# Unrolling two attention layers so that one block's attention and the previous block's MLP share one instruction stream, with six modulations computed inside the first attention

### Which function is being tuned?

```python
mod = jax.nn.silu(condition) @ Wada + bada
sh_a, sc_a, gt_a, sh_m, sc_m, gt_m = jnp.split(mod, 6, axis=1)
xn = _layernorm(x, g1, be1)
xm = xn * (1.0 + sc_a[:, None, :]) + sh_a[:, None, :]
x = x + gt_a[:, None, :] * _attention(xm, Wqkv, Wproj, bproj)
xn = _layernorm(x, g2, be2)
xm = xn * (1.0 + sc_m[:, None, :]) + sh_m[:, None, :]
h = jax.nn.gelu(xm @ W1 + b1, approximate=False)
x = x + gt_m[:, None, :] * (h @ W2 + b2)
```

### What was edited?

The loops of both attention layers are unrolled into six steps, i from -1 to 4. Step i runs the attention of block i, the MLP of block i - 1 and the first norm of block i + 1 in one fixed order per engine; step -1 has only a norm, step 0 only attention and a norm, step 4 only an MLP. The order of each engine's work within a step is the list in `attention_steps`. Drains between dependent DVE instructions become semaphores, norms act on both channel halves in one instruction, and the MLP's hidden tensor and the next block's norm move to other regions. Score products use two PSUM banks instead of four, up-projections three. Modulation 0 alone comes ahead of the first norm; modulation 1 lies in step -1, and modulations 2 to 7 are spread over step 0 of layer 0. The input loads are reordered and given separate semaphores. The exponentials of the state-space decay rates move from the head to step 1.

```diff
-def attention_steps():
-    pe = ["k0", "k1", "q0", "q1", "v0", "score0", "v1"] + [f"score{p}" for p in range(1, PAIRS)]
-    act = ["k0", "k1", "q0", "q1", "v0", "v1", "exp0"]
-    dve = ["sub0"]
-    pool = [f"kbd{p}" for p in range(PAIRS)] + [f"norm{p}" for p in range(PAIRS)]
-    for p in range(PAIRS):
-        pe += [f"tr{p}"] + (["next_mean"] if p == PAIRS - 1 else []) + [f"av{p}"]
-        act += ([f"exp{p + 1}"] if p + 1 < PAIRS else []) + [f"pt{p}", f"o{p}"]
-        dve += ([f"sub{p + 1}"] if p + 1 < PAIRS else []) + [f"inverse{p}"]
-    pe += ["proj0", "proj1", "next_var", "ln2_mean", "ln2_var"]
-    dve += ["next_centred", "x0", "x1"] + DVE_NORMS
-    act += ACT_NORMS
-    pe += [f"up{j}" for j in range(MLP // P)] + ["down0", "down1"]
-    act += [f"gelu{j}" for j in range(MLP // P)]
-    dve += ["end0", "end1"]
+
+def attention_steps(gated):
+    pe, act, dve, pool = [], [], [], []
+    for i in range(-1, NBLK + 1):
+        now, mlp, nxt = 0 <= i < NBLK, i >= 1, i < NBLK - 1
+
+        def add(to, when, *names):
+            to += [f"{n}@{i}" for n in names] if when else []
+
+        def sums(name):
+            return [n for c in range(KC) for n in ([f"{name}{c}_gated"] if gated else []) + [f"{name}{c}"]]
+
+        def sub(k):
+            return f"seen{k}", f"max{k}", f"sub{k}"
+
+        def normalise(k):
+            return f"total{k}", f"inverse{k}"
+
+        add(pe, now, "k0", "k1")
+        add(pe, mlp, "ln2_mean")
+        add(pe, now, "q0", "q1")
+        add(pe, nxt, "next_mean")
+        add(pe, mlp, "ln2_var")
+        add(pe, now, "v0", "score0", "v1")
+        add(pe, nxt, "next_var")
+        add(pe, now, "score1")
+        add(pe, mlp, "up0", "up1", "up2", "up3")
+        add(pe, now, "score2", "tr0")
+        add(pe, mlp, "up4")
+        add(pe, now, "av0")
+        add(pe, mlp, "up5", "up6", "up7")
+        add(pe, now, "score3", "tr1", "av1", "tr2")
+        add(pe, mlp, "down0")
+        add(pe, now, "av2", "tr3", "av3")
+        add(pe, mlp, "down1")
+        add(pe, now, "proj0", "proj1")
+
+        add(act, now, "k0", "k1")
+        add(act, mlp, "ln2_square")
+        add(act, now, "q0", "q1")
+        add(act, nxt, "next_square")
+        add(act, mlp, "ln2_var", "ln2_rstd")
+        add(act, now, "v0", "v1")
+        add(act, nxt, "next_var", "next_rstd")
+        add(act, now, "exp0")
+        add(act, mlp, *(f"gelu{j}" for j in range(4)))
+        add(act, now, "exp1", "pt0")
+        add(act, mlp, *(f"gelu{j}" for j in range(4, 8)))
+        add(act, now, "exp2", "o0", "pt1", "exp3", "o1", "pt2", "o2", "pt3", "o3")
+
+        add(dve, mlp, *sums("x"), "ln2_centred")
+        add(dve, nxt, "next_centred")
+        add(dve, mlp, "ln2_scaled")
+        add(dve, nxt, "next_scaled")
+        add(dve, mlp, "ln2_normed", "ln2_h")
+        add(dve, now, *sub(0), *normalise(0))
+        add(dve, nxt, "next_normed", "next_h")
+        add(dve, now, *sub(1), *sub(2), *normalise(1), *normalise(2), *sub(3), *normalise(3))
+        add(dve, mlp, *sums("end"))
+
+        add(pool, now, "kbd0", "kbd1", "kbd2", "norm0", "kbd3", "norm1", "norm2", "norm3")
     return pe, act, dve, pool
...
-        G = region(WORK, 14336, MLP // P, T)
+        G = region(WC, 11264, MLP // P, T)
...
-        NEXT_A = (region(WORK, 3072, KC, T), region(WORK, 4096, KC, T), region(WORK, 5120, T))
+        NEXT_A = (region(WORK, 9216, KC, T), region(WORK, 10240, KC, T), region(WORK, 20992, T))
...
+            ada("L0_cond_w_adaln1")
+            x_block(0)
+            for i, n in ((1, "wk"), (0, "wq"), (2, "wv"), (3, "wo")):
+                load(WQKVO[:, :, i * D:(i + 1) * D], a[f"L0_cond_{n}"].rearrange(kp, p=P), dma_qkv)
             load(IDENT[:, :], a["ident"], dma_small)
             load(HMASK[:, :], a["head_mask"], dma_small)
+            ada("L0_cond_w_adaln2")
+            x_block(1)
             mask = a["mask"].rearrange("(p r) m -> r p m", r=2)
             for r in range(2):
                 load(KEYU8[64 * r:64 * r + 64, :, :],
-                     mask[r].unsqueeze(0).broadcast_to([64, BATCH // 2, SEQ]), dma_small)
-            load(A1[:, :, :], a["L1_cond_A_log"].rearrange(kp, p=P), dma_small)
+                     mask[r].unsqueeze(0).broadcast_to([64, BATCH // 2, SEQ]), dma_mask)
+            for name in ADA:
+                if not name.startswith("L0"):
+                    ada(name)
+            load(W1A, a["L0_cond_w1"].rearrange(kp, p=P), dma_mlp0)
+            load(W2A, a["L0_cond_w2"].rearrange(kp, p=P), dma_mlp0)
+            for b in range(2, NBLK):
+                x_block(b)
...
+                def claim(bank, *readers):
+
+                    for semaphore, count in reader.get(bank, ()):
+                        pe.wait_ge(semaphore, count)
+                    reader[bank] = readers
+
+                def site_sums(s, bank):
+
+                    site = SITES[s]
+                    claim(bank, (mods_done, s + 1))
+                    pe.wait_ge(dma_ada[site["w"]], 16)
+                    for kind, first in enumerate((site["scale"], site["shift"], site["gate"])):
+                        if first is None:
+                            continue
+                        for c in range(KC):
+                            o = (kind * KC + c) * BATCH
+                            for k in range(KC):
+                                last = nc.tensor.matmul(
+                                    PS[:, bank, o:o + BATCH], ADA[site["w"]][:, k, (first + c) * P:(first + c + 1) * P],
+                                    (CSILU if site["silu"] else COND)[:, k, :], start=(k == 0), stop=(k == KC - 1))
+                    last.then_inc(mods_psum, 1)
...
+                    def others(s):
+                        if l == 0 and i == 0:
+                            site_sums(s, (7, 6, 5)[s % 3])
+
...
+                        average("next_mean", 6, by("dve", "next_centred"), X[:, :, n])
+                    if l == 0 and i < 0:
+                        site_sums(1, 1)
...
+                    if l == 0 and i == 0:
+                        pe.wait_ge(cond_silu_ready, 1)
+                    others(2)
+                    if now:
+                        score(1)
+                    others(3)
+                    if mlp:
+                        up(0, 1, 2, 3)
+                    if now:
+                        score(2)
+                        turn(0)
+                    others(4)
+                    if mlp:
+                        up(4)
+                    if now:
+                        attend(0)
+                    if mlp:
+                        up(5, 6, 7)
+                    if now:
+                        score(3)
+                        turn(1)
+                    others(5)
+                    if mlp:
+                        down(0, 0)
+                    if now:
+                        attend(1)
+                        turn(2)
+                    others(6)
+                    if mlp:
+                        down(0, 1)
+                    if now:
+                        attend(2)
+                        turn(3)
+                    others(7)
+                    if mlp:
+                        down(1, 0)
+                    if now:
+                        attend(3)
+                    if mlp:
+                        down(1, 1)
+                    if now:
+                        for c, bank in enumerate((7, 3)):
                             o = 3 * D + c * P
-                            linear(f"proj{c}", PS[:, c, :], [WQKVO[:, k, o:o + P] for k in range(KC)],
-                                   [AO[:, k, :] for k in range(KC)], KC)
-                        norms(6, 2, "x")
-                        for j in range(MLP // P):
-                            linear(f"up{j}", PS[:, (4 + j) % 8, :],
-                                   [W1A[:, k, j * P:(j + 1) * P] for k in range(KC)], h2, KC,
-                                   (lambda k: after("dve", f"ln2_h{k}")) if j == 0 else None)
-                        last = [None] * KC
-                        for k in range(MLP // P):
...
+                    def gelus(*chunks):
+                        tables(GELU)
+                        for j in chunks:
+                            made("pe", f"up{j}")
+                            f(G[:, j, :], PS[:, (6, 7, 5)[j % 3], :], ACT.Gelu,
+                              bias=vec(cfg["b1"], j)).then_inc(done(f"gelu{j}"), 1)
                         tables(EXP_LN)
...
+                def site_made(s, bank):
+
+                    s_, b_ = SITES[s], PS[:, bank, :]
+                    dve.wait_ge(mods_psum, s + 1)
+                    for kind, first in ((SHIFT, s_["shift"]), (GATE, s_["gate"]), (SCALE, s_["scale"])):
+                        if first is None:
+                            continue
+                        c = VCOL[s_["b"]] + first
+                        last = v.tensor_tensor(MOD[:, s, kind, :, :],
```

(196 more changed lines are left out.)

558 lines of the change are left out of this document (220 added, 338 removed).

### Where does the old version spend its time?

How to read it: one execution, slowest core, us unless ns; L and a number is a source line. 1 busy time by engine, 2 the same in 40 slices (tenths; PEclk the granted TensorE clock), 3 DMA queues, 4 the chain that set the end, 5 groups by cost and what they waited for, 6 DMA issues and landing times.

```text
span 5082.1 us, 84721 instructions
## 1 busy us (share of the span) xinstructions
PE 4595.9 (90%) x32976; PEld 3785.7 (74%) x32976; DVE 4084.4 (80%) x4006; ACT 4179.5 (82%) x6974; POOL 3963.8 (78%) x1066
## 2 busy tenths in 40 slices
PE   7876989989989997877999999999999999999998
PEld 5433878878878883434888888888888888888886
DVE  3344899989989994343899899899898998988996
ACT  2334989989989982335999999999999999999996
POOL 2322979979979992323899899799898998988996
PEclk9987999999999998988999999999999999999999
DMA  3000111111111111000112121121121211211111
GB/s 115 0 0 16 52 43 51 51 38 51 51 38 51 51 54 57 0 0 33 51 56 74 51 75 55 46 78 55 58 67 49 76 55 51 75 51 56 59 59 38
DMA packets 89794, 252.44 MB, mean 50 GB/s; under 512 B 12224, under 2 KB 25920, under 8 KB 89424
## 3 DMA queue, kind: packets, MB, share of 16 engines
q1 hardware_dynamic: 89424, 247.40, 14.3%
HBM read 243.70 MB, written 3.67 MB: 49 GB/s over the span
## 4 chain that ended last, share of the span: by engine, by line
ACT 32%; PE 26%; POOL 19%; issue 17%; DVE 6%; DVEq 0%; POOLq 0%
ACT weights_c L1267 9%; POOL work L1872 8%; PE psum L862 8%; PE psum L674 7%; ACT work L1267 6%; ACT work L1282 6%; PE psum L848 6%; ACT weights_c L1282 5%; POOL weights_c L1872 5%; PE psum L845 4%; POOL work L1904 3%; DVE work L1594 2%; ACT L1057 1%; DVE work L1522 1%; ACT weights_c L1284 1%
## 5 line engine op out<-in xcount | busy, mean ns | idle before, releaser
L1872 POOL TENSOR_TENSOR work<-work,weights_a 128x2048 f32<-128x2048 f32 x512 | 2331.8, 4574 | 256.8 <-DVE work L1594 256.0
L1594 DVE TENSOR_TENSOR_SCAN work<-weights_c,psum 128x512 f32<-128x512 f32 x1366 | 1571.2, 1202 | 126.8 <-PE psum L848 118.1
L862 PE MATMUL psum<-ident,work 128*128 128x128 f32 x8192 | 1242.1, 275 | 20.4 <-POOL work L1872 19.2
L1872 POOL TENSOR_TENSOR weights_c<-weights_c,weights_a 128x2048 f32<-128x2048 f32 x256 | 1167.2, 4574 | 110.1 <-DVE weights_c L1594 109.8
L1267 ACT ACTIVATE work<-work,decay 128x504 f32<-128x504 f32 x1366 | 964.5, 706 | 51.1 <-DVE weights_c L1594 24.7
L862 PEld LDWEIGHTS psum<-ident,work 128*128 128x128 f32 x8192 | 971.3, 143 | 28.2 <-POOL work L1872 26.4
L848 PE MATMUL psum<-ident,work 128*128 128x128 f32 x5464 | 940.2, 275 | 0.0
L1594 DVE TENSOR_TENSOR_SCAN weights_c<-work,psum 128x512 f32<-128x512 f32 x684 | 795.6, 1203 | 84.2 <-PE psum L848 66.4
L1594 DVE TENSOR_TENSOR_SCAN work<-work,psum 128x512 f32<-128x512 f32 x682 | 792.4, 1202 | 61.9 <-PE psum L848 53.9
L848 PE MATMUL psum<-ident,weights_c 128*128 128x128 f32 x3752 | 696.9, 275 | 0.0
L848 PEld LDWEIGHTS psum<-ident,work 128*128 128x128 f32 x5464 | 674.2, 143 | 0.0
(11 more groups left out here) (165 smaller groups left out, 6742.8 us busy)
## 6 DMA issues: line engine op xcount, KB each, us to landing
weights_a<-c_rows SPq DMA_DIRECT2D x384, 512.0 KB, 3.7
weights_c<-in_L_cond_fwd_in_w SPq DMA_DIRECT2D x8, 512.0 KB, 6.8
weights_c<-in_L_cond_fwd_xproj_w SPq DMA_DIRECT2D x4, 1024.0 KB, 8.1
weights_c<-in_L_cond_bwd_in_w SPq DMA_DIRECT2D x8, 512.0 KB, 5.4
weights_c<-in_L_cond_bwd_xproj_w SPq DMA_DIRECT2D x4, 1024.0 KB, 7.7
x_stream<-in_x_t SPq DMA_DIRECT2D x4, 512.0 KB, 6.7
weights_a<-in_L_cond_w SPq DMA_DIRECT2D x2, 1024.0 KB, 10.8
weights_a<-in_L_cond_W SPq DMA_DIRECT2D x2, 1024.0 KB, 8.7
```

Source lines behind the costliest of these rows:

```text
L862: last = nc.tensor.matmul(PS[:, t, j * P:(j + 1) * P], buf["ring"][s % RING][:, j, t * P:(t + 1) * P], IDENT[:, :], start=begins, stop=((s ...
L1594: v.tensor_tensor_scan(buf["ring"][s % RING][:, j, along], buf["decay"][q % DECAYS][:, along], PS[:, 4 + q % LOOKAHEAD, along], 0.0, ALU.mult,
L1872: g.tensor_tensor(state, state, buf["c"][:, s // 2 % 2, s % 2, :].unsqueeze(1).broadcast_to([P, DC, T]), ALU.mult).then_inc(ss["prod_ready ...
```

### What were the times without the change?

| what | value |
|---|---|
| device time, median of 3 (lowest to highest) | 5085.35 us (5085.12 to 5085.72) |
| profiled execution: its own time, its span | 5083.87 us, 5082.1 us |
| busy over the span: PE, DVE, ACT, POOL | 4595.9, 4084.4, 4179.5, 3963.8 us |
| mean granted PE clock, share of full speed | 0.964 |
| instructions in the trace | 84721 |
| DMA | 252.44 MB, mean 50 GB/s |

### What was expected?

Attention and MLP ran serially with PE waiting; a joint step was bounded by PE's 68 us. Attention layers 106 plus head net 17 gave 123 us off 5085: 4962 us, range 4932 to 5000.

### Did it help?

Faster: a run takes 3.1% less time than it did.

The changed kernel takes 4930.58 us (median; 4922.21 to 4935.09) against 5085.53 us (5085.12 to 5087.64) before. The ratio is 0.9693, 95% interval 0.9676 to 0.9709: 155 us less. The profiled execution is the slowest of the four, 4935.09 us, so its span shows 149 of them.

A forecast was written before the change was run, and what follows sets the result against it.

The forecast's parts named there:

- What bounded the attention layers: Layers 0 and 2: attention 48.7 us and MLP 40 us run serially, 87.7 us a block, PE busy 68.
- The joint step: Attention layers: one block's attention with the preceding block's MLP in PE's softmax waits, put at 69 us, three per layer.
- little clock: Joint steps: fewer idle stretches should give back a little of PE's granted clock, then 0.92; no separate size given.
- The lone steps: Each attention layer: first attention without an MLP beside it 49 us, last MLP alone 42 us.
- The head: Start of kernel: with one modulation ahead of the norm, keys start near 28 us instead of 60.2, a gain of 32.
- six spread modulations: First step of layer 0: they return about 5 us of PE each, partly in its waits, put at 15 us.
- The way to a slower kernel: Joint step lasts 89 us, loads and code fetching add 4 per step, head gain lost: about 5110 us; slower 0.02.

### Why the prediction had the right mechanism and too small a gain

The forecast was 4962 us, with a range from 4932; measured were 4930.58, so the gain was 155 us and not 123. A joint step below is one that holds the attention of a block and the MLP of the block before it; a lone step has only one of the two. The main cause of the gain is that the MLP of one block fills PE's waits in the attention of the next: with the MLP put ahead of the attention and all else kept, the kernel took 5118.18 us against 4929.74, which is 188 us more. The earlier start of the first keys gave a further 36.7 us.

- **What bounded the attention layers: right.** They ran a block in 87.6 us with PE busy for about 70, attention and MLP one after the other.
- **The joint step: the step that failed, by its size.** It was put at 69 us: PE's 68 us at the granted clock of the kernel before, 0.92, and 1 us on top, the difference of waits and of the "little clock" that fewer idle stretches give back. Measured were 64.5 us, in all four joint steps whose two ends the trace marks. Waits were small (1.3 us); the clock gave back far more than a little. The 68 us were also read from a stretch of one and a half blocks with too large a share of attention; in whole blocks PE is busy for 68.9 to 70.3 us. These contained matmuls at half speed, behind PE's pauses. Without pauses the granted clock was 1.00, and the same 362 records took 63.2 us. Over six joint steps 4.5 us each are 27, most of what was missing. The run with the MLP ahead of the attention shows that the clock follows the order of the work, not the code's form: 70 to 74 us for these matmuls again, at 0.86 to 0.91. Busy time times granted clock comes to 63 or 64 us in all three kernels, so the row of the kernel before held the right floor. The Trainium skill, "TensorE: Matmul & The Clock Gate", Part 1, says that the array's clock has two levels, 1.2 and 2.4 GHz, set by how busy the engine has been. The trace agrees: an 8-record score product takes 1.94 us in a joint step and 3.68 behind a wait of 7 us.
- **The lone steps: too short in the forecast.** The first attention alone was put at 49 us; in layer 2 it took 54.5 in one profile and 51.5 in another, which took back part of those 27. In both PE waits 7.15 us for DVE at the third score product, where the kernel before had 1.78 and 3.05 us for POOL at the third and fourth. The last MLP, put at 42, took about 39 to 42.
- **The head: right in kind, 5 us too small.** The keys started 36.7 us earlier, not 32. The six spread modulations gave back 8 to 13 us (first step of 61.2 and 66.2 in two profiles, 52.9 with all modulations ahead) where 15 were forecast. They were put at about 5 us of PE each; in the first profile they took 2.8 to 3.0 us, and one 5.2. With all modulations ahead again, the kernel took 4960.14 us, 30 more.
- **The ledger.** In the profiled execution the head gave 36.7, layer 0 51.0, layer 2 63.3 us, and the state-space layers cost 2.1 more: 148.8. Forecast were 32, 38, 53 and 0. The other 6 us to the median difference are run-to-run spread: the profiled execution of the changed kernel lies 4.5 us above its median, that of the kernel before 1.7 below.
- **The way to a slower kernel** was a joint step of 89 us, with 4 us more a step for table loads and code fetching and no gain at the head, put at 5110 us; its own terms add up to at least 5123. The danger was real in the form of the code: with the MLP ahead of the attention the two attention layers took 394.6 and 373.1 us where the kernel before took 351.2 and 352.7, the spread modulations included. It did not come about because the MLP's products stand in those waits. A joint step has four table loads of 1.28 us on ACT where a block had two, and they lie beside PE's work. How large a share each part of the form has in the loss is open; it was not taken apart. Nor was DVE's work for the second pair moved ahead of the norm in the full kernel, which might shorten the lone steps.
- **Which limit sets the joint step now.** PE, narrowly. With 6.9 us more PE work per MLP a joint step grew by 6.4 to 70.9 us. With half the up-projection left out (6.9 us less) it shrank by 1.8 at most, to 62.7 to 63.8, since PE then waited 3.5 us for DVE and lost its full clock behind the wait. Moving DVE's work ahead of that wait opened another, 3.7 us for POOL. The steps then came to 60.8 to 63.6 us with PE idle for 4.5 us in each; only its clock, 1.00 to 0.95, told them apart.

### What carries over to other kernels?

When two serial stages with one engine's waits are laid over each other, take that engine's work at its full clock as the floor of the joint stage. The busy time of a stage with pauses is too long for that, here by about 7 us in 70; busy time times granted clock, over whole blocks, gave the floor within 1 us. The order that makes the overlap can be slower by itself, so it should be judged with the filler in place. Once a step is 98% busy on PE, find out what less PE work would be worth before spending effort on it: here a joint step gave back 0.7 to 1.8 us for 6.9.

### What did the runs show of the hardware that was not expected?

- At the head of the kernel before, the modulations ran at half the speed that they reached inside the attention. There 96 records took 20.7 us, so 24 took 5.2; inside the first attention of the changed kernel, in a second profile of it, 24 such records took 5.3 or 2.8:

```profile
48.08 5.33 PE L942 MATMUL psum<-cond_silu,weights_c 128*128 128x32 f32 x24
...
57.97 2.76 PE L942 MATMUL psum<-cond_silu,weights_c 128*128 128x32 f32 x24
```

  For these two rows the granted clock reads 0.50 (48.08 to 53.41 us) and 1.00 (57.97 to 60.73), so inside the attention the clock is the whole difference.
- At the head the granted clock does not tell this. Between 20 and 40 us of the kernel before it reads 1.00, with 96 records in 20 us:

```profile
20.00:40.00 20.00, 20.00 (x96) 20.00 (x95) 4.50 (x25) 0.00 (x0) 0.00 (x0) 1.00 0.86 280
```

  The traffic of the DMA queues did not slow them: from 38 to 45 us its share is 0.00, and 28 records still took 5.9 us. Nor do the head and their shape: in the second profile of the changed kernel 16 such records took 1.97 us at 12.49 us, with the DMA queues busy. That PE stood at its lower level and the record is missing fits the times, but no run shows it. The Trainium skill, "TensorE: Matmul & The Clock Gate", "Seeing it yourself", warns that the clock's trace events on this chip are sometimes unreliable. Here the durations of like instructions were the safer sign.
- The kernel before varied by 4 us over all its executions and the changed one by 13, though it has fewer idle stretches. Two profiles of the changed kernel put 9.6 of the 13 us into the stretches of the attention layers that still have them.
